# Reordered steps at the border between feed-forward and attention, and a last tile finished in halves

## The edit

On ScalarE the second parts of the next-to-last tile's projection are cast before its v is copied; a copy of one column with the exponential function is put in behind them; and the copy of the last feed-forward result stands before the first exponential of the scores instead of behind it. On GpSimd the fill of the value buffer with ones moves ahead of the third parts, into the last step of the feed-forward layer. In the last layer the last chunk's gate and up get PSUM banks of their own and are issued before the down of the chunk two back; the next-to-last chunk keeps its high and low hidden parts in the free half of the input buffers. The last tile's result goes through copy, transposes, addition and store in two halves of 256 columns each.

```diff
@@ -106,15 +106,19 @@
 
 LAST_UNIT = UNITS - 1
 CHUNKS = TILES * CH
-GATE, UP, DOWN = range(3)
 J_BANK, Y_BANK, O_BANK = 2, 4, 6
+LAST_GATE_BANK, LAST_UP_BANK = 3, 6
 
 
 def gate_bank(q):
+    if q == CHUNKS - 1:
+        return LAST_GATE_BANK
     return 5 if q % 2 == 0 else 0
 
 
 def up_bank(q):
+    if q == CHUNKS - 1:
+        return LAST_UP_BANK
     return 7 if q % 2 == 0 else 1
 
 
@@ -261,6 +265,7 @@
         eps = sb("eps", [P, B * BLK])
         zeros = sb("zeros", [P, B * BLK])
         zcol = sb("zcol", [P, 1])
+        exp_table = sb("exp_table", [P, 1])
         fence = sb("fence", [P, 1])
         st = sb("st", [P, SUB, 6])
         mv = sb("mv", [P, SUB, 2])
@@ -557,6 +562,14 @@
             jobs_to = min(n + 1 + sum(1 for p in JOB_POS if p <= pos) / NG_S, UNITS) * NG_S
             return scores_to, round(jobs_to)
 
+        def hi_of(q):
+
+            return xn_hi[:, 0, :] if q == CHUNKS - 2 else h_hi[:, q % 2 if q < CHUNKS - 1 else 0, :]
+
+        def lo_of(q):
+
+            return xn_lo[:, 0, :] if q == CHUNKS - 2 else h_lo[:, q % 2 if q < CHUNKS - 1 else 0, :]
+
         def splits_to(e):
 
             return (e + 1) * 4
@@ -610,11 +623,16 @@
                                      ).then_inc(s[f"taps_in{u}"], 16)
             attention_loads(sp)
 
-            for t in range(TILES):
+            for t in range(TILES - 1):
                 sp.wait_ge(FS[1]["xadd"], t + 1)
                 sp.dma_start(o_blk[:, t * SUB:(t + 1) * SUB, :],
                              xs(t * SUB, SUB).rearrange("p (n d) -> p n d", d=D)).then_inc(s["stored"], 16)
-            sp.wait_ge(s["stored"], 16 * TILES)
+            for h in range(2):
+                blk = (TILES - 1) * SUB + 2 * h
+                sp.wait_ge(FS[1]["xadd"], TILES + h)
+                sp.dma_start(o_blk[:, blk:blk + 2, :], xs(blk, 2).rearrange("p (n d) -> p n d", d=D)
+                             ).then_inc(s["stored"], 16)
+            sp.wait_ge(s["stored"], 16 * (TILES + 1))
 
         @block.gpsimd
         def _(pool):
@@ -806,6 +824,9 @@
                         pool.wait_ge(f["hhi"], LAST_PAIR + p + 1)
                         g.tensor_tensor(h_lo[:, p % 2, :], hid[:, p % 4, :], h_hi[:, p % 2, :].bitcast(F32),
                                         ALU.subtract).then_inc(f["hlo_pool"], 1)
+                    if p == 2 * CH - 1:
+                        pool.wait_ge(G["stored2"], STORED * 2)
+                        g.memset(vp[:], 1.0).then_inc(T["init"], 1)
                     if p >= PROJECT_FROM:
                         project_step(*divmod(p - PROJECT_FROM, PROJECT_STEPS))
                     if p == SPLIT_EARLY:
@@ -825,8 +846,6 @@
                 pool.wait_ge(FS[1]["mv"], t * SUB + SUB)
                 rstd4(FS[1], t * 2)
 
-            pool.wait_ge(G["stored2"], STORED * 2)
-            g.memset(vp[:], 1.0).then_inc(T["init"], 1)
             for n in range(UNITS):
                 split_max(n * 2 + 1)
                 if n == 0:
@@ -845,10 +864,14 @@
 
         @block.tensor
         def _(pe):
+            def transpose1(dst, src, j):
+
+                return pe.transpose(dst[:, j * P:(j + 1) * P], src[:, j * P:(j + 1) * P], ident[:])
+
             def transpose4(dst, src):
 
                 for j in range(SUB):
-                    mm = pe.transpose(dst[:, j * P:(j + 1) * P], src[:, j * P:(j + 1) * P], ident[:])
+                    mm = transpose1(dst, src, j)
                 return mm
 
             def from_hidden(dst, slot, sl, first):
@@ -1288,7 +1311,7 @@
                     if q == 0:
                         pe.wait_ge(T["ctx"], UNITS * 2 - 1)
                         pe.wait_ge(T["exp"], UNITS * NG_S)
-                    if q >= 2:
+                    if 2 <= q < CHUNKS - 1:
                         pe.wait_ge(f["prod"], q - 1)
                     from_input(q, 0, bank(gate_bank(q)), "gate")
 
@@ -1302,18 +1325,10 @@
                     pe.wait_ge(f["hlo"], q + 1)
                     if c == 0 and t:
                         pe.wait_ge(f["y_out"], t)
-                    pe.matmul(dst, w_hi[2][:, w], h_hi[:, q % 2, :], start=(c == 0), stop=False)
-                    pe.matmul(dst, w_hi[2][:, w], h_lo[:, q % 2, :], start=False, stop=False)
-                    pe.matmul(dst, w_lo[2][:, w], h_hi[:, q % 2, :], start=False, stop=(c == CH - 1)
+                    pe.matmul(dst, w_hi[2][:, w], hi_of(q), start=(c == 0), stop=False)
+                    pe.matmul(dst, w_hi[2][:, w], lo_of(q), start=False, stop=False)
+                    pe.matmul(dst, w_lo[2][:, w], hi_of(q), start=False, stop=(c == CH - 1)
                               ).then_inc(f["dn"], 1)
-
-                def piece(q, kind):
-                    if kind == GATE:
-                        gate(q)
-                    if kind == UP:
-                        up(q)
-                    if kind == DOWN and q >= 2:
-                        down(q - 2)
 
                 def values(n, k):
                     for st in range(len(STEPS)):
@@ -1411,8 +1426,14 @@
                         if q == 0:
                             values(UNITS, 0)
                             values(UNITS, 1)
-                        for kind in (GATE, UP, DOWN):
-                            piece(q, kind)
+                        if q < CHUNKS - 1:
+                            gate(q)
+                            up(q)
+                        if q == CHUNKS - 2:
+                            gate(q + 1)
+                            up(q + 1)
+                        if q >= 2:
+                            down(q - 2)
                         if q == 3:
                             pe.wait_ge(T["ctx"], UNITS * 2 - 1)
                             result_T(UNITS - 1, 0, J_BANK)
@@ -1431,7 +1452,14 @@
                     for q in (CHUNKS - 2, CHUNKS - 1):
                         down(q)
                     pe.wait_ge(f["xadd"], TILES - 1)
-                    result_of_tile_T(TILES - 1)
+                    pe.wait_ge(f["y_out"], TILES)
+                    for j in (0, 1):
+                        mm = transpose1(bank(J_BANK), yS, j)
+                    mm.then_inc(f["yT"], 1)
+                    pe.wait_ge(f["y_out"], TILES + 1)
+                    for j in (2, 3):
+                        mm = transpose1(bank(LAST_GATE_BANK), yS, j)
+                    mm.then_inc(f["yT"], 1)
 
                 f = FS[1]
                 pe.wait_ge(FS[0]["prod"], TILES * CH)
@@ -1650,13 +1678,14 @@
                 for i in range(1, TILES // 2 - 1):
                     pair(i, "middle")
                 pair(TILES // 2 - 1, "last")
+                project_step(LAST - 1, 8)
                 project_step(LAST - 1, 7)
+                a.activation(exp_table[:], zcol[:], ACT.Exp)
+                act.wait_ge(f["y_done"], TILES + 1)
+                a.copy(yS[:], bank(4)).then_inc(f["y_out"], 1)
                 act.wait_ge(G["stored1"], STORED * 2)
                 act.wait_ge(G["stored2"], STORED * 2)
                 exponentials(0, 0, ring(0, SCORE_POS[0]))
-                act.wait_ge(f["y_done"], TILES + 1)
-                a.copy(yS[:], bank(4)).then_inc(f["y_out"], 1)
-                project_step(LAST - 1, 8)
 
             def attention():
                 def place_values(b, g):
@@ -1695,9 +1724,9 @@
 
                 def first_of_chunk(q):
                     act.wait_ge(f["prod"], q + 1)
-                    if q >= 2:
-                        act.wait_ge(f["dn"], q - 1)
-                    a.copy(h_hi[:, q % 2, :], hid[:, q % 4, :]).then_inc(f["hhi"], 1)
+                    if q >= 2 and q != CHUNKS - 2:
+                        act.wait_ge(f["dn"], min(q - 1, CHUNKS - 3))
+                    a.copy(hi_of(q), hid[:, q % 4, :]).then_inc(f["hhi"], 1)
 
                 def project_last(k):
 
@@ -1758,7 +1787,10 @@
                         if c == XT_AT and t + 1 < TILES:
                             input_out(t + 1, J_BANK)
                     first_of_chunk(CHUNKS - 1)
-                    result_of_tile_out(TILES - 1)
+                    act.wait_ge(f["dn"], TILES * CH)
+                    for h in range(2):
+                        w = slice(h * NT // 2, (h + 1) * NT // 2)
+                        a.activation(yS[:, w], bank(Y_BANK)[:, w], ACT.Copy, scale=0.5).then_inc(f["y_out"], 1)
 
                 f = FS[1]
                 for n in range(UNITS):
@@ -2192,7 +2224,7 @@
 
                 def rest_of_chunk(q):
                     dve.wait_ge(f["hhi"], q + 1)
-                    v.tensor_tensor(h_lo[:, q % 2, :], hid[:, q % 4, :], h_hi[:, q % 2, :].bitcast(F32),
+                    v.tensor_tensor(lo_of(q), hid[:, q % 4, :], hi_of(q).bitcast(F32),
                                     ALU.subtract).then_inc(f["hlo"], 1)
 
                 def project_last(k):
@@ -2258,7 +2290,10 @@
                             if c == XT_AT:
                                 tile_rest(t + 1, J_BANK)
                     rest_of_chunk(CHUNKS - 1)
```

(5 more changed lines are left out.)

## What the kernel has to compute

```python
x = L0_attn_a_hidden_states                         # (4, 1024, 128)
x = x + attn_a(layernorm(x), ...)                   # convolution, pooled attention, a small FFN
x = x + ffn(layernorm(x), Wg, Wu, Wd)
x = x + attn_b(layernorm(x), w_in, w_out)           # 16 heads of 8, causal, ALiBi
x = x + ffn(layernorm(x), Wg, Wu, Wd)

def ffn(x, Wg, Wu, Wd):                             # 8 experts, 128 -> 512 -> 128, added up
    return sum((silu(x @ Wg[e]) * (x @ Wu[e])) @ Wd[e] for e in range(8))

def attn_b(x, w_in, w_out):
    q, k, v = heads(x @ w_in.T)
    return merge(softmax(q @ k.T / sqrt(8) + alibi) @ v) @ w_out.T
```

## Where the time went without the edit

| | |
|---|---|
| time, median of 3 runs | 1729.06 us (1727.78 to 1729.42) |
| time of the profiled execution | 1728.12 us |
| its span in the profile | 1726.0 us |
| TensorE busy (PE) | 1643.9 us, 95% of the span |
| VectorE busy (DVE) | 1247.0 us, 72% |
| ScalarE busy (ACT) | 1042.8 us, 60% |
| GpSimd busy (POOL) | 254.2 us, 15% |
| chain that ended last | PE 80%, DVE 12%, ACT 4%, issue 2%, POOL 1% |
| mean granted clock of TensorE | 0.992 of full speed |

### Its profile

The page is one execution under the profiler, slowest core; times in us unless marked ns, Lnnn a source line. Parts: engine busy times, 40 slices in busy tenths (PEclk is TensorE's granted clock), DMA queues, the critical chain, the costliest instruction groups (busy, mean ns, idle before and its releaser), DMA issues.

```text
span 1726.0 us, 28181 instructions
## 1 busy us (share of the span) xinstructions
PE 1643.9 (95%) x10321; PEld 1128.6 (65%) x10321; DVE 1247.0 (72%) x2150; ACT 1042.8 (60%) x1692; POOL 254.2 (15%) x471
## 2 busy tenths in 40 slices
PE   5899999999999999989999999989999999999998
PEld 3567777777777876643333333336888888888886
DVE  6678577766866777778888888874666666666665
ACT  6445755565565555567777777776555555555554
POOL 6522001200210013422212112111000000000000
PEclk8999999999999999989999999999999999999999
DMA  7000001002000023223112111100000000000000
GB/s 220 1 0 1 1 20 42 0 1 51 15 1 1 23 88 109 87 79 94 41 48 62 28 51 54 36 4 1 1 7 7 1 7 7 1 7 1 7 7 6
DMA packets 63427, 52.44 MB, mean 30 GB/s; under 512 B 7984, under 2 KB 58559, under 8 KB 63295
## 3 DMA queue, kind: packets, MB, share of 16 engines
q1 hardware_dynamic: 63120, 50.57, 10.1%
q10 hardware_dynamic: 174, 0.07, 0.0%
HBM read 32.40 MB, written 18.22 MB: 29 GB/s over the span
## 4 chain that ended last, share of the span: by engine, by line
PE 80%; DVE 12%; ACT 4%; issue 2%; POOL 1%; DVEq 0%; ACTq 0%; POOLq 0%
PE ps L1283 7%; PE ps L1281 7%; PE ps L1282 7%; PE ps L1244 6%; PE ps L1132 6%; PE ps L1134 6%; PE ps L1133 5%; DVE negm L2049 4%; PE ps L1109 4%; PE ps L1084 4%; PE ps L851 4%; PE ps L1307 3%; PE ps L1305 3%; PE ps L1306 3%; PE ps L1139 3%; PE ps L1141 3%
## 5 line engine op out<-in xcount | busy, mean ns | idle before, releaser
L2190 DVE SCALAR_TENSOR_TENSOR hid<-sg,ps 128x512 f32<-128x512 f32 x256 | 176.0, 687 | 186.3 <-PE ps L1283 185.2
L1694 ACT ACTIVATE sg<-ps 128x512 f32<-128x512 f32 x256 | 153.4, 599 | 239.3 <-PE ps L1283 237.6
L2059 DVE TENSOR_TENSOR hid<-sg,ps 128x512 f32<-128x512 f32 x256 | 174.9, 683 | 167.8 <-PE ps L1134 123.6
L1609 ACT ACTIVATE sg<-ps 128x512 f32<-128x512 f32 x256 | 153.5, 600 | 226.5 <-PE ps L1134 223.7
L2049 DVE TENSOR_REDUCE negp<-ps 128x2 f32<-128x1024 f32 (+2 forms) x224 | 249.4, 1147 | 43.3 <-PE ps L1072 21.5
L1603 ACT ACTIVATE pr<-ps 128x1024 f32<-128x1024 f32 (+2 forms) x208 | 197.1, 958 | 73.2 <-PE ps L1072 37.5
L1132 PE MATMUL ps<-xn_hi,w_hi 128*128 128x512 f32 x512 | 214.5, 419 | 2.0 <-DVE xn_lo L1825 2.0
L1281 PE MATMUL ps<-xn_hi,w_hi 128*128 128x512 f32 x512 | 203.2, 397 | 0.0
L1134 PE MATMUL ps<-xn_hi,w_lo 128*128 128x512 f32 x512 | 201.9, 394 | 0.0
L1283 PE MATMUL ps<-xn_hi,w_lo 128*128 128x512 f32 x512 | 201.7, 394 | 0.0
L1133 PE MATMUL ps<-xn_lo,w_hi 128*128 128x512 f32 x512 | 201.6, 394 | 0.0
(11 more groups left out here) (252 smaller groups left out, 3029.6 us busy)
## 6 DMA issues: line engine op xcount, KB each, us to landing
qs<-qd SPq DMA_DIRECT2D x60, 96.0 KB
ks<-kd SPq DMA_DIRECT2D x60, 96.0 KB
kd<-qkp SPq DMA_DIRECT2D x14, 256.0 KB, 2.9
qd<-qkp SPq DMA_DIRECT2D x7, 384.0 KB, 2.5
w_raw<-in_Wg SPq DMA_DIRECT2D x4, 512.0 KB, 7.5
w_raw<-in_Wu SPq DMA_DIRECT2D x4, 512.0 KB, 7.6
w_raw<-in_Wd SPq DMA_DIRECT2D x4, 512.0 KB, 8.6
work<-hd SPq DMA_DIRECT2D x8, 256.0 KB, 5.0
```

Source lines behind the costliest of these rows:

```text
L2190: v.scalar_tensor_tensor(hid[:, q % 4, :], sg[:, q % 2, :], 2.0, bank(up_bank(q)), ALU.mult, ALU.mult).then_inc(f["prod"], 1)
```

## Expected

The prediction saw TensorE at the border not busy but waiting in order. Border 2.2, clock 1.5 and end 1.6 us summed to 5.3 us, or 0.3%, for a forecast of 1723.6 us, range 1720.5 to 1726.8.

## On the chip

Run time stayed within half a per cent, down by 0.41%.

The changed kernel takes 1721.91 us (median of 6 runs, 1719.60 to 1724.57) against 1729.26 us: ratio 0.9959, 95% interval 0.9947 to 0.9971, so some 7.1 us or 0.4% faster (5.0 to 9.2 us). The profiled execution took 1722.08 us, with a span of 1720.3 us.

What follows compares the result with a forecast made beforehand.

Steps and rivals of the forecast that it cites:

- the reordered border: Attention border: copy 0.7 us earlier, maxima split before TensorE asks, saving VectorE's 1.51 us loss too; 2.2 us.
- the end in halves: Kernel's end: 0.85 us wait gone, halved copy, transpose and addition overlapping some 0.5, smaller last store perhaps 0.3; 1.6 us.
- The third, the clock: After the border: shorter idle gaps should mostly keep TensorE's clock up; 1.5 us, as an estimate.
- The exponential itself comes 0.8 us later: At the border: the first exponential slips 0.8 us behind the copy, not expected to end a wait.
- the way to the other side: Border gain lost as clock falls, next stage loses some 4 us to buffer order; 1733 us; slower given 0.04.
- The rival: Second feed-forward layer, tile-alone experiment: entry moment and phase set the period; 2.080 us, time of before within 0.5 us.

## Looking back

### Why the prediction was right, and what it had left out

The prediction gave 1723.6 us (1720.5 to 1726.8), 5.3 us faster; measured were 1721.91 us, some 7.1 us faster (5.0 to 9.2). Direction and range held, and so did two of its three terms, the reordered border and the end in halves. The third, the clock, hardly came, and the sum missed the second largest term of the outcome, the new tile. Of the 1.5 us counted for the clock 0 to 0.6 us came, while the tile, which nobody counted, was worth some 3 us; so it is in part luck that the number came so near. The whole change without its new tile took only some 3.3 us less than before (1.7 to 4.8). (5.3 us off the 1729.06 us of before make 1723.8 us, not 1723.6; nothing hangs on it.)

**The main cause** has three parts, in different places. In eight profiled executions of seven kernels each stretch follows the edit that belongs to it. The border's orders save 2.5 to 3.0 us (38.1 to 38.6 us in three profiles with them, 41.0 to 41.2 us in four without, 39.4 us with only the copy, the table load and the fill ahead): the split maxima are there when TensorE asks for them, where it had waited 2.94 us. The end in halves saves 1.3 to 1.4 us (9.5 us in four profiles against 10.8 us in four). And the new tile of one column, by nothing but being allocated, saves 2.2 to 2.7 us in the second feed-forward layer (533.9 to 534.4 us in four with it, 536.5 to 536.6 us in four without) and 0.5 to 0.6 us in the first (650.9 to 651.0 us from its 11th SiLU to its last, and 651.4 to 651.6 us). With that tile alone, and not one instruction changed, the kernel before took 1726.15 us against 1729.49 us (0.9970 to 0.9991); with all of the change but the tile it took 1726.98 us (0.9972 to 0.9990). So between a third and a half of what was measured (2.6 to 3.3 us by the two layers, 3.3 us by the times, of 7.1 us) does not come from the work that the change reorders.

**"The copy comes 0.7 us earlier, and the maxima should be split before TensorE asks; border: 2.2 us."** Right. Up to the fifth exponential the border shrank by 2.4 us. Counted from the last SiLU of the first feed-forward layer, the copy came 0.9 us earlier, and GpSimd's third parts (the third of the bfloat16 parts of q and k) 4.5 us earlier, where about 2 us were expected. With ScalarE's second parts alone back in their old place TensorE waited 3.20 us for the maxima again and 1.6 to 1.7 us of that came back; the other 0.76 us are the copy, the table load and the earlier fill, which were not tried apart.

**"Shorter gaps should mostly keep the clock up; 1.5 us."** This step failed. TensorE's clock fell to its lower level (1.2 of 2.4 GHz) at the border as before; only the stretch at that level became shorter, 6.9 instead of 10.2 us. Up to the fifth exponential, where TensorE waits for others, more time at the lower level cost nothing: 5.0 us of it in the kernel before and 8.2 us in the one with only the new tile allocated both gave 14.7 us. From the fifth to the 21st exponential it cost some 0.45 us for each microsecond; the three profiles with all of the border's orders had 0 to 1.2 us less of it there than before and gained 0 to 0.6 us, and that is all there is for the clock. The gap ahead of the transposes of the last result was still 0.94 us, and VectorE's maxima still made TensorE wait 1.47 us a little later.

**"End: 1.6 us."** Right in kind, a little too large: 1.4 us. Up to the last down it gained 0.74 us (expected 0.85), and behind it 0.66 us (4.86 to 4.20 us from the last matmul of that down to the end of the span; expected some 0.8).

**"The exponential itself comes 0.8 us later, which I don't expect to end a wait."** It came 0.5 us later (5.61 us behind the last SiLU against 5.10 us); the one wait of TensorE at that border that ends with an exponential is 0.27 us. Of the way to the other side (the clock falls all the same, and the attention loses some 4 us to score buffers that turn in another order) the first half came. The attention behind the border did take 2.8 us longer in the profile of the change, but 393.50 us, as before, with the border's changes alone: the order of the buffers was not the cause.

**What the sum left out** is that the diff allocates a tile. It lies ahead of the SiLU's result, the hidden values with their two parts and the result of a tile, and moves all of them by 32 bytes; weights and inputs lie ahead of it and stay. TensorE, busy without a gap at the full clock in that layer, then takes 2.067 instead of 2.080 us for a chunk of nine matmuls (median from SiLU to SiLU). It is the six matmuls of gate and up that go faster (1377 to 1379 ns instead of 1390 to 1392 ns from start to start), though their own operands stay; the three of down, which read the moved hidden parts, take 3 ns more. The rival, that the phase in which the layer is entered sets the period, fell: the period stayed 2.080 us with the border's new orders when the tiles lay as before, and went to 2.067 us with the old orders when they were moved. Which of the moved tiles it is, what in the chip it meets, and whether another shift would do the same, was not tried and stays open.

The Trainium skill, page "SBUF — State Buffer", section "SBUF: two separate sides", says: "PE, ACT, and DVE's dedicated pair never wait on anyone." It says this of ports that engines share, not of a tile's address. The two kernels that differ in places alone differ by 2.7 us in that layer, so places cost TensorE time here; whether it waits on a port or on something else, no run here shows.

**Not settled:** why the clock dipped at the attention's end. In three of the four profiles with edits at the border (the whole change, the one with the second parts put back, the one without the tile) it dipped once or twice, for 3.4 us each, in the attention's last 30 us, and the rest of the attention took 395.6 to 396.3 us instead of 393.5 to 393.7 us. In the kernel with the whole change and in the one without the tile the attention runs in step with the kernel before, to within 0.1 us, up to the first dip, and loses 1.3 to 1.4 us at each dip. These windows are of the kernel with the whole change:

```profile
1125.00:1150.00 25.00, 22.93 (x286) 8.64 (x286) 22.25 (x25) 19.08 (x25) 4.52 (x14) 1.00 0.02 4
1150.00:1163.00 13.00, 10.61 (x84) 2.26 (x83) 1.70 (x11) 10.74 (x13) 0.66 (x4) 0.87 0.01 3
1163.00:1178.00 15.00, 12.96 (x134) 5.42 (x130) 3.11 (x8) 10.46 (x14) 4.29 (x10) 0.89 0.01 1
```

In the fourth, the border's edit alone, it did not dip, nor in the four profiles with the old border. One profile of each kernel does not tell a cause from chance. That low stretches come and go between executions of one kernel is seen in the kernel before: of 23 of its runs the ten with a mean granted clock of 0.990 took 1729.55 to 1733.74 us, the eleven with 0.992 or 0.993 took 1726.68 to 1729.49 us. Where in the span the clock was low, these times don't show. Of the 1.6 us ahead of the border 0.5 are the tile's, as said; the rest lies ahead of the 11th SiLU of the first feed-forward layer, a stretch that took 91.4 to 94.1 us over the profiles, with no order among the kernels.

### What to carry to other kernels

When an engine's programs meet at a border, follow the wait back through every in-order queue: here GpSimd's small split stood behind two long operations that nobody yet needed, and those behind a ScalarE cast that could have run earlier. When a change is worth a few tenths of a percent, allocate its new tiles in the kernel before, unused, and time that too: otherwise a shift of addresses is booked as the work of the change. A stretch that no edit touches and that still changes its length is the sign to look for.

### What the runs showed of the hardware that was not expected

- Moving tiles by 32 bytes changed the pace of float32r matmuls (128 x 512) that have no gaps: 2.080 to 2.067 us for nine, at a granted clock of 1.00, and it came out the same in four profiles with the shift and four without. The matmuls that gained are those whose operands were not moved.
- At the border more time at the lower level of TensorE's clock cost nothing where TensorE waited for other engines (5.0 and 8.2 us of it, the same 14.7 us) and some 0.45 us for each microsecond behind the fifth exponential (3.1 to 5.5 us of it, 25.48 to 26.55 us).
- A one-column exponential takes 0.20 us behind its table load of 1.28 us, and the copies around it needed no load of their own: 747.50 us for the copy, 747.96 us for the first true exponential, without another load. The Trainium skill, page "ScalarE: Activation LUTs", section "What ACT_TABLE_LOAD costs", gives about 1283 ns for the load and about 1380 ns more for a drain. The trace agrees on the load. It shows no such drain: the load began 0.02 us behind the copy ahead of it (745.50 + 0.58, then 746.10 us), and the exponential 0.01 us behind the load (746.10 + 1.28, then 747.39 us).
